# Two attentions on one core: the order of score matmuls in the first, later products and another issuer of small transfers in the second

### What is the reference?

```python
def reference(x, ...):
    # block 1: causal attention
    x = x + layernorm(causal_attn(layernorm(x)))      # softmax(q k^T / sqrt(8)), lower triangle
    # block 2: attention in two classes of keys
    #   sim of each token with a given vector decides its class (pos or not);
    #   a query attends to the 5 first keys and to the keys of its own class;
    #   the 5 first queries get the mean of both classes
    x = x + layernorm(class_attn(layernorm(x)))
    return x
```

### What does the change do?

First stage (`causal` true): in a slot the maxima's scores are interleaved evenly with the ST and PV steps, and every other step of the slot comes after them. Second stage: PV comes two slots after its ST instead of one (with the loading of the values and the waits moved to fit), and SyncE begins the two DMAs of the maxima as soon as they are copied, where ScalarE began them after its next exponential. No instruction's arithmetic, shape or count changes otherwise.

```diff
@@ -180,6 +180,9 @@
     return steps + left
 
 
+LAG = {True: 1, False: 2}
+
+
 def turn_steps(causal, first, last):
 
     steps = []
@@ -188,19 +191,21 @@
     for m in range(STEPS):
         for kb in range(NB):
             slot = 4 * m + kb
-            load = [Step(k, batch=load_at[slot]) for k in ("load", "lay")
-                    ] if slot in load_at and not (last and load_at[slot] == 2) else []
-            steps += load[0:1]
+            lag = LAG[causal]
+            load, lay = ([Step(kind, batch=load_at[at])] if at in load_at and not (last and load_at[at] == 2) else []
+                         for kind, at in (("load", slot), ("lay", slot + 1 - lag)))
+            steps += load
 
             others = [Step("ST", m, kb, use=n) for n in range(len(exp_uses(causal, kb)))]
-            if slot > 0 or not first:
-                values = [Step("PV", (slot - 1) // 4, (kb - 1) % 4, use=n) for n in range(1 if causal else 2)]
+            lag = LAG[causal]
+            if slot >= lag or not first:
+                values = [Step("PV", (slot - lag) // 4, (slot - lag) % 4, use=n) for n in range(1 if causal else 2)]
                 if causal:
                     others += values
                 else:
                     others = others[0:2] + values[0:1] + others[2:4] + values[1:2]
             maxima = [] if last and m + 2 >= STEPS else [Step("S", m + 2, use=n) for n in MAXIMA_AT[causal][kb]]
-            others += load[1:2]
+            others += lay
             if kb == 1 and not (last and m + 1 == STEPS):
                 others.append(Step("mT", m + 1))
             if kb == 2 and (m > 0 or not first):
@@ -216,7 +221,14 @@
             if not causal:
                 others += work_of(NEG_EVEN, 0, True, slot) + work_of(NEG_ODD, 1, True, slot)
             others += work_of(POST_EVEN, 0, True, slot) + (work_of(PREP2_EVEN, 0, True, slot) if causal else [])
-            steps += spread(maxima, others, causal)
+            if causal:
+                slots = [o for o in others if o.kind in ("ST", "PV")]
+                placed = [(n / len(maxima), 0, n) for n in range(len(maxima))] + [((n + 0.5) / len(slots), 1, n)
+                                                                                 for n in range(len(slots))]
+                steps += [(maxima, slots)[which][n] for _, which, n in sorted(placed)]
+                steps += [o for o in others if o.kind not in ("ST", "PV")]
+            else:
+                steps += spread(maxima, others, causal)
     return steps
 
 
@@ -239,7 +251,8 @@
 
 def after_steps(causal):
 
-    steps = [Step("PV", -1, NB - 1, use=n) for n in range(1 if causal else 2)] + [Step("OT", -1)]
+    steps = [Step("PV", -1, kb, use=n) for kb in range(NB - LAG[causal], NB) for n in range(1 if causal else 2)]
+    steps.append(Step("OT", -1))
     if not causal:
         return steps + work_of(POST_ODD, 1, True)
     left = [k for k, at in PREP2_EVEN if at >= SLOTS]
@@ -821,13 +834,8 @@
                         m = step.m
                         act.wait_ge(g["mT_ready"], part.through("mT_ready", step))
                         apart(act)
-                        if causal:
-                            act.dma_start(qpad[MAX_ROW:ROWS, (m // 4) % 2, m % 4], mT[:, m % 2, :]
-                                          ).then_inc(g["max_row%d" % (m % 2)], 16)
-                            return
-                        for j in range(2):
-                            act.dma_start(qrow[HALF * j + MAX_ROW2:HALF * j + ROWS2, (m // 4) % 2, 2 * (m % 4):2 * (m % 4) + 2],
-                                          mT[6 * j:6 * j + 6, m % 2, :]).then_inc(g["max_row%d" % (m % 2)], 16)
+                        act.dma_start(qpad[MAX_ROW:ROWS, (m // 4) % 2, m % 4], mT[:, m % 2, :]
+                                      ).then_inc(g["max_row%d" % (m % 2)], 16)
 
                     def part_work(part):
                         up, thru = part.upto, part.through
@@ -839,7 +847,7 @@
                             if kind == "ST":
                                 heads, queries = exp_uses(causal, kb)[step.use]
                                 if step.use == 0:
-                                    act.wait_ge(g["pv_done"], up("pv_done", step) - 2)
+                                    act.wait_ge(g["pv_done"], up("pv_done", step) - 3 + LAG[causal])
                                 act.wait_ge(g["st_ready"], thru("st_ready", step))
                                 src = st[:, banks[0], 0:queries * len(heads)].rearrange("p (h q) -> p h q", q=queries)
                                 nc.scalar.activation(E[:, kb, heads[0]:heads[-1] + 1, 0:queries],
@@ -858,7 +866,7 @@
                                 act.wait_ge(g[name], up(name, step))
                                 nc.scalar.copy(mT[:, m % 2, :], misc[:, banks[0], :].bitcast(BF16)[0:12, 0:512]
                                                ).then_inc(g["mT_ready"], 1)
-                                late = step
+                                late = step if causal else None
                             elif kind == "oT":
                                 act.wait_ge(g["post_psum"], thru("post_psum", step))
                                 act.wait_ge(g["y_psum"], up("y_psum", step))
@@ -1256,6 +1264,13 @@
                                     for j in range(2):
                                         sp.dma_start((q_scr, k_scr)[s][not step.two][batch, j, t, :, :],
                                                      parts[64 * j:64 * (j + 1), s, p, :]).then_inc(g["stored%d" % s], 16)
+                            elif kind == "mT" and not causal:
+                                sp.wait_ge(g["mT_ready"], thru("mT_ready", step))
+                                apart(sp)
+                                for j in range(2):
+                                    sp.dma_start(qrow[HALF * j + MAX_ROW2:HALF * j + ROWS2, (m // 4) % 2,
+                                                      2 * (m % 4):2 * (m % 4) + 2],
+                                                 mT[6 * j:6 * j + 6, m % 2, :]).then_inc(g["max_row%d" % (m % 2)], 16)
                             elif kind == "x_new1" and not causal:
                                 sp.wait_ge(g["x_done"], thru("x_done", step))
                                 apart(sp)
```

### Where does the old version spend its time?

The page is one execution under the profiler, slowest core; times in us unless marked ns, Lnnn a source line. Parts: engine busy times, 40 slices in busy tenths (PEclk is TensorE's granted clock), DMA queues, the critical chain, the costliest instruction groups (busy, mean ns, idle before and its releaser), DMA issues. The chain is left out here.

```text
span 998.2 us, 22384 instructions
## 1 busy us (share of the span) xinstructions
PE 792.5 (79%) x6789; PEld 349.5 (35%) x6789; DVE 723.8 (73%) x1374; ACT 605.9 (61%) x1161; POOL 321.5 (32%) x623
## 2 busy tenths in 40 slices
PE   2179998887878888889843389989898889898994
PEld 1034444443444443444322023333333233333332
DVE  3176777885859878586636578898989688888842
ACT  1135666665656666656542067777777677777782
POOL 3243544555445545534433010131313121212020
PEclk9578999998999999899886579999999899999997
DMA  4423502425232242401033300303030303020000
GB/s 126 121 71 72 121 24 60 116 63 128 57 78 78 58 123 66 119 12 51 17 83 101 88 2 3 71 13 71 13 72 13 73 13 72 13 71 13 3 13 11
DMA packets 52017, 59.15 MB, mean 59 GB/s; under 512 B 9062, under 2 KB 43830, under 8 KB 51894
## 3 DMA queue, kind: packets, MB, share of 16 engines
q1 hardware_dynamic: 50844, 56.91, 23.0%
q10 hardware_dynamic: 1056, 0.79, 0.3%
HBM read 29.48 MB, written 27.30 MB: 57 GB/s over the span
## 5 line engine op out<-in xcount | busy, mean ns | idle before, releaser
L945 DVE TENSOR_REDUCE nm<-work 128x2 f32<-128x1024 f32 (+4 forms) x608 | 512.3, 879 | 142.0 <-PE work L678 98.2
L845 ACT ACTIVATE E<-st 128x512 f32<-128x512 f32 (+1 forms) x864 | 452.8, 586 | 162.5 <-PE st L697 85.9
L722 PE MATMUL pv<-E,vpad 128*32 128x256 f32 x2048 | 165.4, 395 | 10.5 <-ACT oT L854 8.7
L676 PE MATMUL work<-kk,qpad 98*128 98x256 bf16 (+3 forms) x512 | 139.1, 313 | 28.9 <-DMA kk<-k_scr 14.9
L703 PE MATMUL st<-qpad,kk 101*128 101x256 bf16 (+3 forms) x512 | 109.5, 312 | 35.0 <-ACT E L845 23.9
L669 PE MATMUL work<-kk,qpad 50*128 50x512 bf16 x512 | 115.4, 405 | 25.1 <-DVE nm L945 15.8
L1104 POOL TENSOR_SCALAR_AFFINE_SELECT E<-E 128x512 f32<-128x512 f32 x128 | 82.1, 642 | 165.2 <-ACT E L845 164.9
L697 PE MATMUL st<-qpad,kk 53*128 53x512 bf16 x512 | 124.6, 388 | 1.5 <-ACT E L845 1.2
L731 PE MATMUL pv<-E,vpad 128*32 128x512 f32 (+3 forms) x1024 | 99.1, 460 | 8.9 <-POOL E L1104 7.2
L678 PE MATMUL work<-tri_sb,id 128*128 128x128 bf16 x512 | 100.8, 225 | 0.0
L1119 POOL CAST nms<-nm 128x16 bf16<-128x16 f32 x64 | 13.1, 205 | 244.5 <-DVE nm L945 244.5
(11 more groups left out here) (134 smaller groups left out, 849.5 us busy)
## 6 DMA issues: line engine op xcount, KB each, us to landing
q_scr<-parts SPq DMA_DIRECT2D x192, 64.0 KB, 2.0
k_scr<-parts SPq DMA_DIRECT2D x192, 64.0 KB, 2.0
qpad<-q_scr SPq DMA_DIRECT2D x64, 192.0 KB, 4.0
kk<-k_scr SPq DMA_DIRECT2D x16, 384.0 KB, 6.5
kk<-k_scr SPq DMA_DIRECT2D x32, 192.0 KB, 5.0
x_all<-x SPq DMA_DIRECT2D x8, 256.0 KB, 5.7
out<-x_all SPq DMA_DIRECT2D x8, 256.0 KB, 2.3
qpad<-mT ACTq DMA_DIRECT2D x64, 6.0 KB
```

What stands on the lines that cost most here:

```text
L676: mm = nc.tensor.matmul(o, qpad[0:MAX_ROW, par, c, h, i * 128:(i + 1) * 128], kk[0:MAX_ROW, par, p * S:p * S + keys], start=True, stop=False)
L722: mm = nc.tensor.matmul(pv[32 * h:32 * h + VW, cut], vpad[:, par, kb, 4 * c + h, :], E[:, kb, h, cut], start=(kb == 0 and step.use == 0), ...
L845: nc.scalar.activation(E[:, kb, heads[0]:heads[-1] + 1, 0:queries], src, ACT.Exp, scale=SCALE).then_inc(g["exp_done"], 1)
L945: nc.vector.tensor_reduce(dst, src, AX.X, ALU.max, negate=True).then_inc(g["max_done"], 1)
```

### How long did it take before?

| | |
|---|---|
| time, median of 3 runs | 1008.59 us (1006.7 to 1010.57) |
| time of the profiled execution | 1000.05 us, span 998.2 us, mean granted clock 0.929 |

### What was expected?

The prediction took no engine as full in the second stage, with VectorE busy 284 of 330 us and at most about 46 us to gain. Terms 15 + 5 + 8 = 28 us took 1008.6 to 980 us, range 954 to 1006.

### Did it help?

The edit saved 3.0% of the run time.

| | before | after |
|---|---|---|
| median time, 4 runs each | 1007.91 us (1006.7 to 1010.57) | 979.82 us (971.54 to 980.92) |
| ratio of after to before | | 0.970, 95% interval 0.9643 to 0.9757 |
| profiled execution: time, span | 1000.05, 998.2 us | 980.54, 978.8 us |
| first stage, up to the second's first scores matmul | 555.7 us | 545.1 us |
| second stage, from there to the end | 442.5 us | 433.7 us |

The change makes the kernel 3% faster, 28 us by the medians; the forecast was 980 us. The profiled execution of before lies 8 us under its own median, so its two traces differ by 19 us only, 10.6 us of it in the first stage and 8.8 us in the second. TensorE's clock is not the reason: the mean granted clock was 0.929 before and 0.924 after.

The account below looks back on a forecast made before the run.

Parts of the forecast that it names:

- SyncE as the issuer: Second stage: SyncE starting the maxima's DMAs removes ScalarE's hole, 1.27 us in each of 32 steps; 15 us gained.
- the reason given for the half: Second stage: because VectorE is 86% busy, only half of TensorE's 29.3 us wait at the outputs' transposition counts, 15 us.
- ScalarE's idle time: Second stage: the hole after ScalarE's two DMA issues, about 40 us in all, goes away when SyncE issues.
- The first stage's order: First stage: alternating fills TensorE's 41.1 us wait for ScalarE to free a bank; 8 us gained after the counter-effect.
- The second part: First stage, against the gain: small work last leaves VectorE without maxima for the slot's rest; it already waits 60.7 us.
- Products two slots behind: Products' 40.6 us wait for ScalarE goes, most returns at transposed scores; 5 us gained, mostly after 910 us.
- No queueing behind SyncE's bulk loads: Second stage: SyncE's bulk loads were through before the copy in the step viewed, so no queueing behind them was expected.

### Why the time was right and two of its three terms were not

The total came out as forecast, 28 us, in part by luck: one term was half of what it measured, and one did not come. The main causes of the 28 us are two. In the first attention, maxima's scores between the transposed scores give TensorE work while it waits for a free PSUM bank: that order alone took the kernel from 1006.7 to 990.9 us. In the second attention, SyncE begins the small DMAs of the maxima in ScalarE's place: that alone took it to 990.6 us. The third part, products two slots behind, gave nothing: alone 1005.9 us, ratio 1.0016 (0.9983 to 1.0049).

**SyncE as the issuer: forecast 15 us, measured 16.** The size and the path came, the reason given for the half did not. The argument was that ScalarE, held up by two DMA issues (its next exponential 1.27 us late), holds TensorE up at the transposition of the outputs, 29.3 us in all, and that half of this would reach the end, as VectorE is 86% busy. The trace of before bears out the hold-up. The profile names transposed scores as what ended ScalarE's 1.27 us, but these were through at 790.56 us; the records of the two DMAs end at 791.27, the exponential starts at 791.39, and the transposition waits behind it:

```profile
790.01 0.55 PE L697 MATMUL st<-qpad,kk 53*128 53x512 bf16 x2
...
792.04 0.42 PEld L740 LDWEIGHTS st<-near_sb,oT 128*128 128x128 f32 x4 [1.17 <-ACT E L845]
```

With SyncE as issuer alone, the transposition's wait fell by 17.4 us to 11.9, VectorE's wait of 10.3 us behind it was gone, and the second stage took 428.0 instead of 442.5 us. So 17.4 us went and nearly all of it, 14.5 us, reached the end; that this is about half of 29.3 is luck. TensorE's waits for VectorE to read maxima did rise, from 20.6 to 34.4 us, but what VectorE would have cost or given otherwise was not tried. That the maxima arrive earlier is not the gain: in the kernel before, no transposed score waits for their DMA from 600 to 960 us. ScalarE's idle time did not go, though the forecast said so: the hole behind the issue went, but in 28 of 32 steps ScalarE idles 0.92 to 1.11 us soon after the copy, and waits for transposed scores. The gain came through TensorE, which stood behind ScalarE. The Trainium skill, DMA: Bandwidth & Descriptors, section "Issuing engines are not separate DMA queues", says that starting DMAs from another engine saves only the issuing sequencer's time, which it calls usually small relative to the DMA. The trace agrees on what is saved, the hole of up to 1.27 us behind the issue, but here the issuer was an engine for which another one waited in every step, and this small time was worth 1.6%.

**The first stage's order: forecast 8 us, measured about 16.** The mechanism was right and the size was half. The forecast took one wait, 41.1 us for a free bank, as what alternation fills, and set against it that VectorE would lack maxima's scores during the block of small work. The second part was the mistake. VectorE's wait for scores fell, from 60.7 to 30.2 us. With the maxima between the transposed scores, but one of each slot back among the small work, the kernel took 989.6 us, all of the gain; with small work last, but the transposed scores in a row, 1002.3 us. So small work last costs nothing; alone it is worth 2 us by the medians and 4 by the ratio, 0.9957 (0.9927 to 0.9987), and on top of the interleaving nothing that can be told (990.9 us with it).

One slot of the first stage shows the wait that was filled. Before, with three transposed scores ahead, the fourth waits for the exponential that reads its bank, and TensorE, which keeps to its list, stands:

```profile
306.24 0.32 PEld L703 LDWEIGHTS st<-qpad,kk 101*128 101x128 bf16 x3
306.29 0.65 PE L703 MATMUL st<-qpad,kk 101*128 101x384 bf16 x3
306.83 1.71 ACT L845 ACTIVATE E<-st 128x384 f32<-128x384 f32 x4
307.44 0.10 PEld L703 LDWEIGHTS st<-qpad,kk 101*128 101x128 bf16 x1 [0.88 <-ACT E L845]
```

After, in a slot of the same kind, two maxima's scores (L689) run in between, and the fourth waits half as long:

```profile
299.99 0.33 PE L689 MATMUL work<-kk,qpad 98*128 98x384 bf16 x1
...
300.21 0.33 PE L716 MATMUL st<-qpad,kk 101*128 101x384 bf16 x1
...
300.38 0.33 PE L689 MATMUL work<-kk,qpad 98*128 98x384 bf16 x1
...
300.92 0.10 PEld L716 LDWEIGHTS st<-qpad,kk 101*128 101x128 bf16 x1 [0.44 <-ACT E L853]
```

From 120 to 500 us the transposed scores' weight loads wait 41.1 us for ScalarE before, 19.4 after, 23.7 with the interleaving alone and 48.5 with small work last alone. In nine profiled executions the second stage's first scores start at 555.7 to 563.5 us in the five kernels without the interleaving and at 542.7 to 547.4 us in the four with it. The clock does not make this difference: with a granted clock of 0.96 from 120 to 500 us in each, three kernels without it come to 558.2 to 560.2 us and two with it to 544.7 and 547.4.

**Products two slots behind: forecast 5 us, measured none.** The forecast said that most of the 40.6 us in which products wait for ScalarE would come back at the transposed scores, which need the same bank to be read, and kept 5 us for the end of the program. Half of that wait did go (21.0 us with the lag alone), but not to that bank: the transposed scores' wait for ScalarE stayed (18.5 and 19.5 us). Much of it came back at the products themselves, as gaps in which the profile shows nothing to wait for, 34.3 us before and 48.6 with the lag. From 600 to 960 us the products' weight loads lost 11.6 us of waits in all, and those of both kinds of scores gained about 11. So the second stage became no shorter: 445.5 us with the lag alone, and 441.5 to 443.0 in the four kernels with ScalarE as issuer and no lag.

In all three pairs of profiled executions that differ in the lag alone, the one with it is longer: 445.5 to 442.5 us, 438.6 to 428.0 us with SyncE as issuer, 433.7 to 427.0 us in the whole change. About 4 us of this is a second stop of TensorE at the jump back of the loop. The six kernels without the lag stop there once, for 3.3 to 3.8 us, with no engine to wait for; the three with the lag stop twice, 3.2 to 3.6 us and then 3.8 to 4.6 us, and the instruction queue moves three packets around it instead of two. With SyncE as issuer the lag also makes transposed scores wait for the maxima's DMA from 600 to 960 us: 4.5 and 4.1 us with it, 0.8 and none without. The Trainium skill, Runtime: NRT & Kernel Launch, section "Instruction fetch mechanics", says that a taken branch whose target is not at hand makes the engine wait for a fetch of instructions; the packets agree with this, but that the stops are such fetches, and why the longer lag has two, was not tried. In time the cost is not shown: each beside its own measurement of the kernel before, the whole change has a ratio of 0.9728 without the lag (976.8 us) and 0.970 with it (979.8 us), and the intervals overlap (0.9682 to 0.9774, 0.9643 to 0.9757).

**No queueing behind SyncE's bulk loads: nearly right.** The forecast expected no transfer to wait there. 30 of the 32 transfers of the whole change start within 0.1 us of the copy's end; two start 1.3 and 1.4 us late, behind loads of queries and keys, and transposed scores then wait 1.57 and 0.99 us for the maxima. The rest of their 4.1 us follows transfers that started at once. Without the lag, SyncE's latest transfer started 0.4 us after the copy. Here the copy ends at 716.73 us, and the transfer begins behind the bulk load:

```profile
716.16 0.57 ACT L867 COPY mT<-st 12x512 bf16<-12x512 bf16 x1
...
717.03 0.84 SPq L612 DMA_DIRECT2D kk<-k_scr  x2
718.05 1.53 SPq L1271 DMA_DIRECT2D qpad<-mT  x2
723.14 0.49 PE L710 MATMUL st<-qpad,kk 53*128 53x512 bf16 x2 [1.57 <-DMA qpad<-mT]
```

So the total of 28 us came out as forecast because the first stage gave twice its term, while the lag's 5 us did not come. By the single parts, 16 and 16 us, the sum would be 32 us. Where the 4 us between went is not shown: the traces lay some to the lag, but without the lag the kernel gained 28 us too, and each part's interval is wider than 4 us.

### What carries over to other kernels?

When several products in a row use a short ring of PSUM banks, put independent work for the same engine between them in its list; here this was worth about 16 us, where moving other work out of the way was worth 2 to 4. Beginning a DMA costs time on the engine that begins it (here up to 1.27 us for two small ones, and TensorE waited behind): give it to an engine for which nothing waits, and check that its bulk loads don't stand in front. A wait that a longer lag removes counts only if no other wait stands in its place or right behind it; the length of the stage, not the total of one wait, tells this.

### What did the runs show of the hardware?

The jump back of the second stage's loop stops TensorE for 3.2 to 3.8 us in all nine kernels, and a second time, for 3.8 to 4.6 us, in the three with products two slots behind, though the loop holds the same work. That it is the jump's is read from its place, between the second and the third of the four turns. With only one weight load and its matmul between the two stops, VectorE and ScalarE run dry: after the change they wait 7.2 and 7.4 us there.

The stop costs more than its length, as the granted clock falls with it. Before the change it was 1.00 (the level of 2.4 GHz) from 777 to 779 us, 0.86 from 779 to 781, where TensorE had no work, 0.50 (the level of 1.2 GHz) from 781 to 787, though TensorE worked again from 781.7 on, and 1.00 from 788. Eight products take 1.08 us at the lower level and 0.64 at the full one. With the second stop, after the change, it is 0.50 from 766 to 775 us.
